# New states from turned rows in DRAM, the finished state in its own buffer, and batch 1 normalised in the attention stage

## The edit

Beside the rows of x1, a second copy, `x1_turned_rows`, holds them transposed within 32 x 32 blocks, written wherever x1 is written. `hT` of a new batch is loaded from that copy by eight transfers, in turn 0 too, where TensorE had formed it from the rows. The finished state lands in a buffer of its own (`landing`), the result and its residual live in `x_rows`, and the new rows load into `state_rows` as soon as the turn before has used it. Batch 1's x1 is formed in the attention stage as batch 0's is, and the attention loop of VectorE and the pairs of the DMA queue are written out without loops. ScalarE splits new rows ahead of its gate activations, VectorE takes the residual, its statistics and scaling in another order, and the last batch is normalised and stored in two halves from two queues. TensorE's branch for an adjacency without a low part comes first. Cut to its core:

```diff
+        def turn_rows(b, g):
+
+            tiles = slice(g * GROUP, (g + 1) * GROUP)
+            if b:
+                dve.wait_ge(turned_stored[g], 16 * b)
+            dve.wait_ge(x1_ready, 2 * b + g + 1)
+            nc.vector.transpose(x1_turned[:, g], tile_blocks(x1[:, tiles, :])).then_inc(x1_turned_ready, 1)
...
-        EARLY = {(0, 4): (join_parts, 0), (0, 6): (join_parts, 1), (1, 0): (join_parts, 2), (1, 1): (normalise, 0), (1, 3): (take_stats, 1), (1, 5): (normalise, 1)}
-        LATE = {(0, 6): (take_stats, 0), (0, 7): (take_moments, 0), (1, 0): (take_variance, 0), (1, 2): (join_parts, 3),
-                (1, 3): (take_moments, 1), (1, 4): (take_variance, 1)}
+        EARLY_AT = {(0, 4): (join_parts, 0), (0, 6): (join_parts, 1), (1, 0): (join_parts, 2), (1, 1): (normalise, 0),
+                    (1, 3): (take_stats, 1), (1, 5): (normalise, 1)}
+        LATE_AT = {(0, 6): (take_stats, 0), (0, 7): (take_moments, 0), (1, 0): (take_variance, 0), (1, 1): (turn_rows, 0),
+                   (1, 2): (join_parts, 3), (1, 3): (take_moments, 1), (1, 4): (take_variance, 1), (1, 5): (turn_rows, 1)}
+        EARLY, LATE = ({(b + at, it): (stage, b, part) for b in range(2) for (at, it), (stage, part) in table.items()}
+                       for table in (EARLY_AT, LATE_AT))
...
-    result = adj_rows[:, 6:8, :].rearrange("p a (t f) -> p (a t) f", f=FEAT)
-
-
-    last_rows = hT[0].rearrange("p a n -> p (a n)").rearrange("p (k t a) -> p k t a", k=BLOCKS, t=NT)
-
-    rows, turned, elu = shared.state_rows, shared.late_rows, shared.elu
+    landing = adj_rows[:, 6:8, :].rearrange("p a (t f) -> p (a t) f", f=FEAT)
+    last_rows = hT[0].rearrange("p a (t f) -> p (a t) f", f=FEAT)
+
+    rows, turned, elu, result = shared.state_rows, shared.late_rows, shared.elu, shared.x_rows
     unit_m = [shared.x_rows[:, 2 * w:2 * w + 2, :] for w in range(2)]
     unit_x = [shared.x_rows[:, 4 + 2 * w:6 + 2 * w, :] for w in range(2)]
...
-        if j == 0:
-            return [(1, q) for q in range(QUARTERS)] if isinstance(pair, int) and pair == 0 else []
-        if j == TURNS - 1 or isinstance(pair, int) and pair == PAIRS - 1:
+        if j in (0, TURNS - 1) or isinstance(pair, int) and pair == PAIRS - 1:
...
-        def bring_back(n):
-
-            known(4 * n + 4, 4 * n - 2, 4 * n)
-            sp.wait_ge(h_lo_ready, 4 * n + 4)
+            if b < 2:
+                for g in range(2):
+                    sp.wait_ge(x1_stored[g], 16 * (b + 1))
+                    sp.wait_ge(turned_stored[g], 16 * (b + 1))
+            else:
+                for w in range(2):
+                    sp.wait_ge(x1_saved[w], 32 * (b - 1))
+                    sp.wait_ge(turned_saved[w], 32 * (b - 1))
+
+        def bring_back(n, to):
+
             for j in range(ROWS):
                 if j % 2 == 0:
                     sp.wait_ge(state_turned, 4 * n - 4 + j + 2)
                 for i in range(ROWS):
-                    src = turned[SUB * i:SUB * (i + 1), :, :, :].rearrange("p (k j) t a -> p k j (t a)", k=KC)[:, :, j, :]
-                    dst = rows[SUB * j:SUB * (j + 1), :, :, :].rearrange("p (k i) t a -> p k i (t a)", k=KC)[:, :, i, :]
+                    src = turned_blocks[SUB * i:SUB * (i + 1), :, j, :]
+                    dst = to[SUB * j:SUB * (j + 1), :, i, :]
                     sp.dma_start(dst, src).then_inc(back_loaded, 16)
-        def load_residual(n, b):
-
-            known(256 * n, 32 * b)
-            sp.wait_ge(back_loaded, 256 * n)
-            if not (isinstance(b, int) and b == 0):
-                saved(b)
-            sp.dma_start(turned[:, :, :, :], x1[b]).then_inc(residual_loaded, 16)
-
-        def load_rows(b):
-
-            known(QUARTERS * (b - 1), 32 * b)
-            if isinstance(b, int) and b == 1:
-                sp.wait_ge(h_lo_ready, 4)
-            else:
-                sp.wait_ge(y_ready, QUARTERS * (b - 1))
+        def load_residual(b):
+
+            if b:
+                sp.wait_ge(stored, 16 * b)
+            for w in range(2):
+                sp.wait_ge(x1_saved[w], 16 * window_use(min(b + 2 + (b + 1) % 2, BATCHES - 1), 2 + w))
+                sp.wait_ge(turned_saved[w], 16 * window_use(min(b + 2 + (b + 1) % 2, BATCHES - 1), 2 + w))
+            sp.dma_start(result[:, :, :], x1[b]).then_inc(residual_loaded, 16)
+
+        def load_rows(n, b):
+
+            sp.wait_ge(h_lo_ready, 4 * n + 4)
             saved(b)
-            sp.dma_start(rows[:, :, :, :], x1[b]).then_inc(rows_loaded, 16)
+            sp.dma_start(rows[:, :, :], x1[b]).then_inc(rows_loaded, 16)
         def set_state(s, b):
-            sp.wait_ge(rows_turned, KC * b)
-            for j in range(ROWS):
-                for i in range(ROWS):
-                    src = turned[SUB * j:SUB * (j + 1), :, :, :].rearrange("p (k i) t b -> p k i (t b)", k=KC)[:, :, i, :]
-                    sp.dma_start(hT[s][SUB * i:SUB * (i + 1), :, j * FEAT:(j + 1) * FEAT], src).then_inc(hT_loaded, 16)
+            src = x1_turned[b].rearrange("(j a) (k i) t b -> k i a j (t b)", a=SUB, i=ROWS)
+            for i in range(ROWS):
+                for k in range(KC):
+                    sp.dma_start(hT[s][SUB * i:SUB * (i + 1), k, :].rearrange("a (j n) -> a j n", j=ROWS), src[k, i]).then_inc(hT_loaded[s], 16)
         def store(b):
             sp.wait_ge(y_normal, b + 1)
             sp.dma_start(out_tiles[b], result[:, :, :]).then_inc(stored, 16)
-        def turn(pair, j, following=True):
+        def turn(pair, j):
             n = TURNS * pair + j
-            first = isinstance(n, int) and n == 0
-            b, ahead = finished(pair, j), next_batch(pair, j)
-            last_pair = isinstance(pair, int) and pair == PAIRS - 1
-            if not first:
-                bring_back(n)
-                if b is not None:
-                    load_residual(n, b)
-                    if not (last_pair and j):
-                        load_rows(ahead)
-                        set_state((j + 1) % 2, ahead)
-            units = units_of(pair, j)
-            for at in range(0, len(units), 2):
-                for b_, q in units[at:at + 2]:
-                    save_unit(b_, q)
-                if first and at == 0:
-                    for b_, q in units[2:]:
-                        load_unit(b_, q)
-            if first:
-                load_rows(1)
-            if following:
-                coming = units_of(pair, j + 1) if j < TURNS - 2 else units_of(pair + 1, 1) if j == TURNS - 2 else []
-                for b_, q in coming:
+            b, coming = finished(pair, j), next_batch(pair, j)
+            changing = j in (0, TURNS - 1) and coming < BATCHES
+            if changing:
+                load_rows(n, coming)
+                if n == 0:
+                    sp.wait_ge(adj_free, 1)
+                    set_state(0, 0)
+                else:
+                    sp.wait_ge(state_turned, 4 * n)
+                set_state((j + 1) % 2, coming)
+            if b is not None and b >= 0:
+                load_residual(b)
+                if b:
+                    sp.wait_ge(y_ready, 4 * b)
+                bring_back(n, landed_rows)
+            elif n:
+                sp.wait_ge(h_lo_ready, 4 * n + 4)
+                bring_back(n, rows_blocks)
+            for b_, q in units_of(pair, j):
+                save_unit(b_, q)
+            if b is not None and b >= 0:
+                store(b)
+            if j < TURNS - 1:
+                if j == 0 and pair and units_of(pair, 1):
+                    sp.wait_ge(stored, 16 * (b + 1))
+                for b_, q in units_of(pair, j + 1):
                     load_unit(b_, q)
-            if first:
-                set_state(1, 1)
-            elif b is not None:
-                store(b)
-
-        for g in range(2):
-            sp.wait_ge(mixed_stored[g], 16 * (BATCHES - 1))
-        turn(0, 0)
-        with sp.Fori(0, PAIRS - 2) as pair:
-            for j in range(1, TURNS):
+
...
-            def turn_first():
-
-                for q, (c, k) in enumerate(PIECES):
-                    for t in range(PER_BANK):
-                        dst = upper[q][:, t * P:(t + 1) * P]
-                        nc.tensor.matmul(dst, h_hi[:, c * PER_BANK + t, chunk(k)], ident_r[:, :], start=(t == 0), stop=False,
-                                         skip_group_check=True)
-                        last = nc.tensor.matmul(dst, h_lo[:, c * PER_BANK + t, chunk(k)], ident_r[:, :], start=False, stop=True,
-                                                skip_group_check=True)
-                    last.then_inc(first_turned, 1)
-
...
-            def exp_unit(i):
-                if i < len(units):
-                    elu_exp(*units[i])
-
-            exp_unit(0)
             neighbours_hi(n, 0)
-            exp_unit(1)
-            if first:
-                first_state()
+            if isinstance(n, int) and n == 0:
+                act.wait_ge(hT_loaded[0], 128)
+                for c in range(HALVES):
```

(185 more changed lines are left out.)

296 lines of the change are left out of this document (132 added, 164 removed).

## The program it belongs to

```
x: (8, 1024, 256), adj: (1024, 1024) of 0 and 1
graph attention:  h = x W;  e = leaky_relu(s1 + s2^T) * adj;  att = softmax(e)
                  g = elu(att h + beta h)
x1 = layernorm(x + g)                               # rows
three gated steps, from h = x1:
    a = adj h                                       # the same for both halves of av
    z = sigmoid(w3 [a, a] + u3 h + b);  r = sigmoid(w4 [a, a] + u3 h + b)
    c = tanh(w5 [a, a] + u5 (r h) + b)
    h = (1 - z) h + z c
out = layernorm(x1 + h)
```

## Where the time went without the edit

| what | before |
|---|---|
| time, median of 3 | 1564.08 us (1563.98 to 1567.07) |
| profiled execution: its own time, its span | 1567.0 us, 1565.2 us |
| mean granted TensorE clock, share of full speed | 0.962 |
| TensorE matmul busy | 1439.7 us (92%) |
| VectorE busy, ScalarE busy | 1019.7 us (65%), 756.5 us (48%) |
| ScalarE's split of new rows (L1181) waiting for their load | 82.3 us, 7 times |
| VectorE's residual addition (L1398) waiting for its load | 62.6 us, 7 times |
| VectorE's transposition of 128 x 1024 (L1340) | 14 times, 1220 ns each |

### Its profile

How to read it: one execution, slowest core, us unless ns; L and a number is a source line. 1 busy time by engine, 2 the same in 40 slices (tenths; PEclk the granted TensorE clock), 3 DMA queues, 4 the chain that set the end, 5 groups by cost and what they waited for, 6 DMA issues and landing times. The chain is left out here.

```text
span 1565.2 us, 21018 instructions
## 1 busy us (share of the span) xinstructions
PE 1439.7 (92%) x7333; PEld 1203.6 (77%) x7333; DVE 1019.7 (65%) x2110; ACT 756.5 (48%) x1291; POOL 46.3 (3%) x49
## 2 busy tenths in 40 slices
PE   5899999999888999996899999689999997799994
PEld 4899999999766777775677777567777875678773
DVE  4697877778356777574776665576666647455566
ACT  3899998998333444332244443134444313343331
POOL 0000000000000000000000000000000000000000
PEclk8999999999998999998999999889999998999997
DMA  6002111113043221313322223323221332111121
GB/s 202 28 15 68 54 54 41 54 54 108 15 118 85 68 58 45 87 54 113 84 68 61 66 58 93 108 66 76 58 58 41 87 103 54 54 27 28 27 81 54
DMA packets 107839, 104.55 MB, mean 67 GB/s; under 512 B 40288, under 2 KB 98400, under 8 KB 105696
## 3 DMA queue, kind: packets, MB, share of 16 engines
q1 hardware_dynamic: 107744, 103.33, 23.8%
HBM read 47.72 MB, written 24.12 MB: 46 GB/s over the span
## 5 line engine op out<-in xcount | busy, mean ns | idle before, releaser
L1034 PE MATMUL lower<-adjT_hi,state_hi 128*128 128x512 f32 x768 | 304.9, 397 | 12.8 <-issue 7.1
L1034 PE MATMUL lower<-adjT_hi,state_lo 128*128 128x512 f32 x768 | 304.4, 396 | 0.0
L1059 PE MATMUL upper<-aT_hi,gate_hi 128*128 128x512 f32 x384 | 158.2, 412 | 58.5 <-ACT adj_rows L1193 46.7
L1034 PEld LDWEIGHTS lower<-adjT_hi,state_hi 128*128 128x128 f32 x768 | 144.9, 189 | 49.7 <-issue 13.1
L1034 PEld LDWEIGHTS lower<-adjT_hi,state_lo 128*128 128x128 f32 x768 | 144.8, 189 | 35.6
L1059 PE MATMUL upper<-aT_hi,gate_lo 128*128 128x512 f32 x384 | 156.5, 407 | 0.0
L1059 PE MATMUL upper<-aT_lo,gate_hi 128*128 128x512 f32 x384 | 156.3, 407 | 0.0
L1354 DVE SCALAR_TENSOR_TENSOR reset<-reset,adj_rows 128x512 f32<-128x512 f32 x96 | 64.9, 688 | 138.2 <-ACT reset L1203 138.2
L1159 ACT ACTIVATE aT_hi<-lower 128x512 fp32r<-128x512 f32 x96 | 56.5, 596 | 184.3 <-PE lower L1034 184.3
L1059 PEld LDWEIGHTS upper<-aT_hi,gate_hi 128*128 128x128 f32 x384 | 75.1, 195 | 82.2 <-ACT adj_rows L1193 49.3
L1222 ACT ACTIVATE cand<-lower,bias 128x512 f32<-128x512 f32 x96 | 66.2, 690 | 140.3 <-DVE adj_rows L1383 101.8
(11 more groups left out here) (146 smaller groups left out, 3284.3 us busy)
## 6 DMA issues: line engine op xcount, KB each, us to landing
state_rows<-late_rows SPq DMA_DIRECT2D x368, 64.0 KB, 2.1
state_rows<-x_rows SPq DMA_DIRECT2D x8, 1024.0 KB, 4.8
x_in<-in_x_dram SPq DMA_DIRECT2D x7, 1024.0 KB, 7.3
mixed_rows<-mixed SPq DMA_DIRECT2D x14, 512.0 KB, 3.2
x_rows<-mixed_rows SPq DMA_DIRECT2D x28, 256.0 KB, 4.3
x_rows<-in_x_dram SPq DMA_DIRECT2D x28, 256.0 KB, 4.3
x_rows<-x_rows SPq DMA_DIRECT2D x28, 256.0 KB, 3.2
adj_rows<-late_rows SPq DMA_DIRECT2D x112, 64.0 KB, 2.0
```

Source lines behind the costliest of these rows:

```text
L1034: last = nc.tensor.matmul(lower[q][:, :], w, m, start=(i == 0), stop=(i == len(prods) - 1))
L1059: last = nc.tensor.matmul(bank_, w, m, start=(start and i == 0), stop=(stop and i == len(prods) - 1), skip_group_check=True)
```

## On the chip

The kernel now needs 5.1% less time.

The changed kernel takes 1485.11 us (median of 4 runs, 1480.99 to 1492.35), the kernel before 1565.09 us: a ratio of 0.9493 with a 95% interval of 0.9454 to 0.9531, 80 us less.

A forecast was written before the change was run, and what follows sets the result against it. TensorE was taken to set the pace in the gated turns. From 1564 us, 72 (batch changes), 22 (first two turns) and 4 (end) came off, 4 (attention) and 10 (short waits) went on: 1480 us, range 1458 to 1512.

The forecast's parts named there:

- The loss at the batch changes: Where pairs change batches: TensorE loses some 24 us each time; three changes won back, -72 us.
- short waits of 10 us: At seven batch changes: VectorE's residual work before its second reset gate makes TensorE wait 1.5 us each, charged 10 us.
- a steady turn: Gated turns: TensorE busy throughout, 184 matmuls at 173 per 40 us, about 42.5 us a turn.
- The step that failed: Batch changes: the shared buffer delays new rows, their split and the gate activation TensorE awaits; ending that order gives -72 us.
- VectorE's costs: VectorE's added work: 4 us charged for the attention, 10 us for residual addition, statistics and scaling at batch changes.
- Its slowest case: Waits move to VectorE's residual behind landing transfers, nothing else won, 19 us attention work shows: 1583 us; chance of slower 0.03.
- The first two turns: Start of the gated stage: 18 us short in matmuls, plus 64 small ones that go; estimate -22 us.
- The small matmuls: Before the first two turns: 64 small matmuls that the change removes, counted within the -22 us.
- The end: End of the kernel: the last batch in halves that overlap the last turn, -4 us.
- The attention: Attention stage: VectorE gets batch 1's normalisation and four transpositions, 19 us of work, most fits; charged 4 us.

## Review

### Why the prediction was right in its time, and half right in its reason

The kernel went from 1565.1 to 1485.1 us, against a forecast of 1480 (1458 to 1512). The main cause of the gain is where VectorE scales the finished batch. The kernel before did it last in its turn; the store that waits for it stood in the DMA queue ahead of the next turn's 16 landing transfers, so a whole chain (landing of the finished state, load of its residual, load of the new rows, their split, gate activation) began 11 us late in three turns: 705.67 us where half of the state was turned at 694.6, in the first of them. The scaling itself also stood ahead of the next turn's first subtractions. With those 8 instructions of a batch (2.67 us) alone moved between the two reset gates, and every buffer and transfer as before, the kernel took 1501.8 us: 63 us less, where the whole change takes 80 off. At the batch changes alone, counted from turn to turn, it won 57.9 us of the 64.2 that the whole change wins there. With only the store moved behind the landing, and the scaling left late, it took 1537.6 us.

- The loss at the batch changes, put at 72 us and taken to vanish but for short waits of 10 us, was read well: counted from turn to turn (each beyond the 43.0 us of a steady turn, which was put at 42.5) it was 76.8 us and is 12.6. It was read from matmul counts (106 + 136 where a steady stretch issues 346), and such a count needs no cause.
- The step that failed is the cause: "ScalarE must first split the new batch's rows (L1181), whose load cannot start until the finished state, in the same buffer, has been added to its residual". The dependence is real, but it does not make 24 us a change: left in place, with the scaling early, it and all else together cost 18.9 us at three changes. With the transfers forced into that order in the changed kernel, scaling early, it took 1500.8 us, 16 more than with the order free; with the buffers parted but the scaling of the batch that finishes in a pair's last turn late it took 1516.5, outside the forecast's range. So the time came out right by luck as far as the cause goes: the prediction knew the earlier scaling only as one of VectorE's costs, but the same diff carried it. Its slowest case, in which the wait only moves to VectorE's residual, is in part what the late scaling brings back: TensorE then waits 27.0 us on the reset parts behind that addition, against 6.8. The wait list names the last link; the first link, a store waiting in the queue for another engine's last instruction, shows only when the chain is followed back by its start times.
- The first two turns, put at 22 us, gave 21.7: they now lose nothing beyond 43.0 us each. That is read from the traces alone. The small matmuls, counted as 64 in the prediction, are 32 in the trace of before and take 3.6 us (416.8 to 420.4), and two waits of TensorE on parts of batch 1's state stand there that are gone from after:

```profile
PE lower L1034 <- DVE state_lo L1333: 5.7, 1, 5.7
PE upper L1059 <- DVE hT_lo L1389: 5.6, 1, 5.6
```

How much each part of the change gave in the first two turns was not tried; moving the scaling alone gave 2.2 us there.

- The end was mis-sized and had the wrong sign: 4 us less were forecast, 4.6 more came (64.4 to 69.0 us after the last turn's start). Up to VectorE's last instruction it did get 5.1 us shorter (61.4 to 56.3), but with the scaling alone moved in the kernel before that stretch is 56.3 us as well, so the normalising in two halves is not shown to have done it. The stores behind it, put at nothing, took 9.7 us more (3.0 to 12.7): the new loads and stores have four groups of 32 rows outermost, and the stores moved at about 90 GB/s with a DMA share of 0.27 (1472 to 1481 us), where those before ran at 340. Recut with 32 partitions outermost, the end shrank from 69.0 to 57.8 us and the kernel took 1473.9 us. The Trainium skill, "DMA: Bandwidth & Descriptors", section "Rules for kernel authors", says that an outermost dimension of fewer than 16 confines a transfer to at most that many DMA engines; by that rule four of 16, a share of 0.25, carry these, and the trace's share of 0.27 agrees. The same section of the Trainium skill says that issuing from several engines adds no bandwidth; the trace agrees, as the loads of this shape, from SyncE alone, ran at 96 GB/s (1451 to 1457 us) and the stores, from SyncE and ScalarE together, at 90.
- The attention, charged with 4 us, lost 3.9 (its last matmul with the attention weights ends at 405.0 us against 401.2), but the first gated matmul came only 0.7 us later (408.7 against 408.0), since the idle time before it, for which the profile shows no releaser, fell from 4.9 to 1.7 us. That the order of TensorE's two branches did this is argued, not tried.

### What to carry to other kernels

A queue that issues in order makes a store with nothing behind it in the data into the gate of everything behind it in the queue: put a store where its data will be ready when the queue comes to it, and have the producer make it early, even if nobody needs it. When a wait costs a kernel time, follow it back by start times to the first link that began later than its data allowed, before new buffers are built: here 8 moved instructions a batch gave 63 us, where a new data path, more memory traffic and a rewritten schedule, with that move among them, gave 80. Look at the DMA share beside the rate: here transfers at about a quarter of the rate (90 GB/s against 340), with a share of 0.27, had the wrong outermost dimension, and recut they ran at 258 GB/s with a share of 0.94.

### What the runs showed of the hardware

A wait of TensorE can cost more than its length. In before, the window in us, its length, then busy us (x instructions) of TensorE's matmuls, its weight loads, VectorE, ScalarE and GpSimd, and the granted clock, DMA share and GB/s:

```profile
720.00:730.00 10.00, 1.92 (x9) 1.20 (x7) 5.93 (x21) 0.00 (x0) 0.00 (x0) 0.74 0.53 184
730.00:740.00 10.00, 5.75 (x16) 4.59 (x17) 7.02 (x10) 7.11 (x12) 1.64 (x1) 0.57 0.06 25
740.00:750.00 10.00, 9.27 (x40) 6.99 (x39) 6.79 (x11) 3.80 (x6) 0.00 (x0) 1.00 0.39 86
```

TensorE was busy 1.92 of 10 us, and in the next 10 us it was granted 0.57 of full speed, near its lower level of 1.2 GHz, before it was back at 1.00. The one long wait in this stretch lasts 12.3 us, and the three turns around it take 25.2 us more than steady ones; the lower clock is part of the difference, how large a part was not measured. The remaining waits of after, 2.8 us at the longest on the reset parts, leave the clock at 1.00 in the two windows of 40 us of the first change.

Sixteen small transfers of 64 KB cost the queue 10.4 to 10.7 us of issue in the median of every kernel here (7.5 to 12.8 in single groups), about 0.65 us each; a transfer of 1 MB mostly costs 0.3 to 0.45 us of issue. Where a chain begins with such a group, its issue time is a link of its own.
